# First stage of the last graph layer: node part over two steps, residual rows loaded apart, VectorE's order changed, indices three blocks ahead

## The diff under test

The node part of chunk n+2 is turned, copied, made hidden and rectified in step n; what follows is done in step n for chunk n+1 (turning back, product) and chunk n (layernorm). The residual rows get a tile and a load of their own, `res`. VectorE weighs block n+1 first in its step and scans before it scales. The index tile is written three blocks ahead instead of two. The product of the two slots of a block lies in two banks instead of halves of one.

```diff
+        xn, res, h_out = ([ph.sb(f"{n}{s}", [P, R, D]) ...
-        turn_b, mix_b = bank[0:2], bank[2]
+        turn_b, mix_b = bank[0:2], (bank[2], bank[7])
...
# SyncE
             def load_x(n, i, s):
                 if not fresh(n):
-                    sp.wait_ge(n_used, n - 1)
                     sp.wait_ge(node.turned, n - 1)
...
+            def load_res(n, i, s):
+                if not fresh(n):
+                    sp.wait_ge(n_used, n - 1)
+                    hold(sp, ph.passed)
+                sp.dma_start(flat(res[s][:]), table_rows(st["x3_tab"], first_node(st, n) + RUN)).then_inc(res_in[s], 16)
             def step(n, i, s, first, last):
+                if there(n + 3, BLOCKS):
+                    load_x(*ahead(n, i, s, 3))
                 if there(n + 2, BLOCKS):
-                    load_x(*ahead(n, i, s, 2))
                     load_same(*ahead(n, i, s, 2))
                     load_own(*ahead(n, i, s, 2))
+                    load_res(*ahead(n, i, s, 2))
...
# VectorE
-                dve.wait_ge(x_in[s], 16 * (i + 1))
-                nc.vector.tensor_tensor(node.v[s][:], node.v[s][:], xn[s][:], ALU.add).then_inc(n_used, 1)
+                dve.wait_ge(res_in[s], 16 * (i + 1))
+                nc.vector.tensor_tensor(node.v[s][:], node.v[s][:], res[s][:], ALU.add).then_inc(n_used, 1)
...
             def step(n, i, s, first, last):
                 more = there(n + 1, BLOCKS)
+                if more:
+                    weigh(*ahead(n, i, s, 1))
                 n_reduce(n)
                 if more:
-                    weigh(*ahead(n, i, s, 1))
+                    add_up(*ahead(n, i, s, 1))
                 n_scale(n, i, s)
                 if more:
-                    add_up(*ahead(n, i, s, 1))
                     n_add(*ahead(n, i, s, 1))
...
# ScalarE
             def step(n, i, s, first, last):
                 more = there(n + 1, BLOCKS)
+                if more:
+                    put_share(*ahead(n, i, s, 1))
+                if there(n + 3, BLOCKS):
+                    index(*ahead(n, i, s, 3))
+                if more:
+                    n_keep(*ahead(n, i, s, 1))
+                n_root(n)
                 if there(n + 2, BLOCKS):
-                    index(*ahead(n, i, s, 2))
+                    n_copy(n + 2)
+                    n_relu(n + 2)
                 if more:
-                    node.copy(act, n + 1, node_turn)
-                    put_share(*ahead(n, i, s, 1))
-                n_root(n)
-                soften(n, i, s)
-                if more:
-                    n_relu(n + 1)
-                    n_keep(*ahead(n, i, s, 1))
+                    soften(*ahead(n, i, s, 1))
                     n_squares(*ahead(n, i, s, 1))
...
# TensorE
             def step(n, i, s, first, last):
                 more = there(n + 1, BLOCKS)
                 if more:
-                    n_turn(*ahead(n, i, s, 1))
-                mix(n, i, s)
-                if more:
-                    n_hide(n + 1)
-                    turn(*ahead(n, i, s, 1))
                     n_back(n + 1)
                     n_multiply(n + 1)
+                    turn(*ahead(n, i, s, 1))
+                if there(n + 2, BLOCKS):
+                    n_turn(*ahead(n, i, s, 2))
+                    n_hide(n + 2)
+                if more:
+                    mix(*ahead(n, i, s, 1))
...
```

More of the change, by code:

```diff
@@ L3425, in sage_first @@
         src_i = [ph.sb(f"src_i{s}", [P, G], I32) for s in (0, 1)]
-        xn, h_out = ([ph.sb(f"{n}{s}", [P, R, D]) for s in (0, 1)] for n in ("xn", "h_out"))
+        xn, res, h_out = ([ph.sb(f"{n}{s}", [P, R, D]) for s in (0, 1)] for n in ("xn", "res", "h_out"))
         h_t, square = ph.sb("h_t", [P, BLOCK]), ph.sb("square", [P, R, D])
@@ L3433, in sage_first @@
              "squared reduced rooted n_chain")
-        gathered, same_in, own_in, stored, x_in, h_stored = ([ph.sem(f"{n}{s}") for s in (0, 1)] for n in (
-            "gathered", "same_in", "own_in", "stored", "x_in", "h_stored"))
+        gathered, same_in, own_in, stored, x_in, res_in, h_stored = ([ph.sem(f"{n}{s}") for s in (0, 1)] for n in (
+            "gathered", "same_in", "own_in", "stored", "x_in", "res_in", "h_stored"))
         block = ph.ctx.enter_context(nc.Block())
-        turn_b, mix_b = bank[0:2], bank[2]
+        turn_b, mix_b = bank[0:2], (bank[2], bank[7])
         node_turn, node_hidden, node_rows, node_out = bank[3:7]
@@ L3488, in _ @@
                 load_own(s, 0, s)
+                load_res(s, 0, s)
+            load_x(2, 1, 0)
             over_pairs(sp, BLOCKS, step)
@@ L3601, in soften @@
                     act.wait_ge(stored[s], 16 * i)
-                nc.scalar.activation(out[s][:], mix_b[:, s * G * D:(s + 1) * G * D].rearrange("p (t d) -> p t d", d=D),
-                                     ACT.Relu).then_inc(finished, 1)
+                nc.scalar.activation(out[s][:], mix_b[s][:, 0:G * D].rearrange("p (t d) -> p t d", d=D), ACT.Relu).then_inc(finished, 1)
             def n_relu(n):
@@ L3628, in n_root, with n_copy @@
                 nc.scalar.activation(root[:], var[:], ACT.Sqrt, scale=1.0 / D, bias=st["eps"][:]).then_inc(rooted, 1)
+            def n_copy(n):
+                act.wait_ge(node.turned, n + 1)
+                if not fresh(n, 1):
+                    act.wait_ge(hidden, n)
+                nc.scalar.activation(node.rows_t[:], node_turn[:], ACT.Copy).then_inc(node.copied, 1)
             def step(n, i, s, first, last):
                 more = there(n + 1, BLOCKS)
+                if more:
[5 more added lines that the diff above has]
+                n_root(n)
                 if there(n + 2, BLOCKS):
-                    index(*ahead(n, i, s, 2))
+                    n_copy(n + 2)
+                    n_relu(n + 2)
                 if more:
-                    node.copy(act, n + 1, node_turn)
-                    put_share(*ahead(n, i, s, 1))
-                n_root(n)
-                soften(n, i, s)
-                if more:
-                    n_relu(n + 1)
-                    n_keep(*ahead(n, i, s, 1))
+                    soften(*ahead(n, i, s, 1))
                     n_squares(*ahead(n, i, s, 1))
@@ L3646, in _ @@
             put_share(0, 0, 0)
-            node.copy(act, 0, node_turn)
+            index(2, 1, 0)
+            n_copy(0)
             n_relu(0)
             n_keep(0, 0, 0)
+            n_copy(1)
+            n_relu(1)
+            soften(0, 0, 0)
             n_squares(0, 0, 0)
@@ L3668, in mix @@
                 for q in range(G):
-                    k = (s * G + q) * D
-                    ins = nc.tensor.matmul(mix_b[:, k:k + D], run_t[s][:, q * P:(q + 1) * P], st["w_run"][0][0:K, :],
+                    ins = nc.tensor.matmul(mix_b[s][:, q * D:(q + 1) * D], run_t[s][:, q * P:(q + 1) * P], st["w_run"][0][0:K, :],
                                            start=True, stop=True)
@@ L3703, in step @@
                 if more:
-                    n_turn(*ahead(n, i, s, 1))
-                mix(n, i, s)
-                if more:
-                    n_hide(n + 1)
-                    turn(*ahead(n, i, s, 1))
                     n_back(n + 1)
                     n_multiply(n + 1)
+                    turn(*ahead(n, i, s, 1))
[4 more added lines that the diff above has]
+                    mix(*ahead(n, i, s, 1))
             n_turn(0, 0, 0)
             n_hide(0)
-            turn(0, 0, 0)
             n_back(0)
             n_multiply(0)
+            turn(0, 0, 0)
+            n_turn(1, 0, 1)
+            n_hide(1)
+            mix(0, 0, 0)
             over_pairs(pe, BLOCKS, step)
```

## The computation

```python
def _wsage_conv(x, src, dst, ew, lin_w, lin_b, W):
    w = _segment_softmax(ew, dst, n)
    h = x @ lin_w.T + lin_b
    agg = segment_sum(w[:, None] * h[src], dst)
    agg = agg / max(count, 1)[:, None]
    return agg @ W
src = concatenate([edge_src, arange(n)]); dst = concatenate([edge_dst, arange(n)])   # self loops
h = relu(_wsage_conv(x, src, dst, ew, lin1_w, lin1_b, W1))
out = _wsage_conv(h, src, dst, ew, lin2_w, lin2_b, W2)
...
x = _layernorm(x + out)
```

## Where the time went without the edit

| what | value |
|---|---|
| time, median of 3 | 7837.56 us |
| profiled execution, its time / its span | 7855.39 us / 7853.6 us |
| busy in the span | PE 52%, VectorE 67%, ScalarE 49%, GpSimd 65% |
| the changed stage in the trace | about 6056 to 6830 us |
| DMA in all | 784.67 MB, mean 100 GB/s |

### One profiled run, no edit

How to read it: one execution, slowest core, us unless ns; L and a number is a source line. 1 busy time by engine, 2 the same in 40 slices (tenths; PEclk the granted TensorE clock), 3 DMA queues, 4 the chain that set the end, 5 groups by cost and what they waited for, 6 DMA issues and landing times. The chain is left out here.

```text
span 7853.6 us, 106860 instructions
## 1 busy us (share of the span) xinstructions
PE 4057.0 (52%) x17071; PEld 2876.6 (37%) x17071; DVE 5255.9 (67%) x10055; ACT 3826.2 (49%) x10108; POOL 5136.2 (65%) x5069
## 2 busy tenths in 40 slices
PE   1000677774255557656665665666665777622222
PEld 1000455553133335434444443333332555422222
DVE  5212788888599977768878886777776666533333
ACT  0000566664299973238866665666665444311110
POOL 0675677775677437777756665777776555577777
PEclk9999888886577765766667776666666777755555
DMA  1122344443244435445545553222221555422222
GB/s 44 20 24 40 119 145 146 146 145 102 62 131 133 122 98 121 117 109 135 135 121 139 137 136 96 55 56 55 55 56 51 169 172 168 144 61 61 59 57 55
DMA packets 941414, 784.67 MB, mean 100 GB/s; under 512 B 538844, under 2 KB 686540, under 8 KB 940982
## 3 DMA queue, kind: packets, MB, share of 16 engines
q1 hardware_dynamic: 784536, 603.05, 25.9%
q0 software_dynamic: 156800, 180.84, 11.3%
HBM read 499.87 MB, written 294.03 MB: 101 GB/s over the span
## 5 line engine op out<-in xcount | busy, mean ns | idle before, releaser
L1007 POOL DMA_INDIRECT sa_ends<-x_tab,sa_src_i x392 | 401.6, 1024 | 368.5 <-ACT sa_src_i L3589 271.6
L1007 POOL DMA_INDIRECT ka_two<-pairs,ka_pair_i x392 | 370.1, 944 | 285.0 <-ACT ka_pair_i L748 170.6
L1007 POOL DMA_INDIRECT ab_two<-att_rows,ab_pair_i x392 | 398.5, 1017 | 233.4 <-issue 160.7
L3071 POOL DMA_INDIRECT x_tab<-ab_out,ab_put_i x392 | 452.1, 1153 | 135.8 <-issue 135.8
L1618 POOL DMA_INDIRECT x_tab<-mb_run,mb_put_i x392 | 400.7, 1022 | 205.8 <-issue 95.3
L1007 POOL DMA_INDIRECT ga_ends<-x_tab,ga_src_i x392 | 426.1, 1087 | 139.4 <-issue 108.5
L1007 POOL DMA_INDIRECT gb_ends<-h_tab,gb_src_i x392 | 403.2, 1029 | 173.6 <-issue 107.9
L1007 POOL DMA_INDIRECT aa_ends<-x_tab,aa_src_i x392 | 387.2, 988 | 190.2 <-issue 104.8
L3935 PE MATMUL bank<-ident,sb_pay 128*65 128x128 f32 x392 | 109.3, 433 | 741.1 <-DVE sb_pay L3822 741.1
L1007 POOL DMA_INDIRECT ma_ends<-in_x,ma_dst_i x392 | 412.4, 1052 | 119.5 <-issue 112.2
L1007 POOL DMA_INDIRECT ma_ends<-in_x,ma_src_i x392 | 393.1, 1003 | 135.0 <-issue 127.0
(11 more groups left out here) (609 smaller groups left out, 16410.8 us busy)
## 6 DMA issues: line engine op xcount, KB each, us to landing
att_rows<-aa_term SPq DMA_DIRECT2D x98, 268.0 KB
x_tab<-ma_wide SPq DMA_DIRECT2D x98, 264.0 KB
ma_xn<-in_x SPq DMA_DIRECT2D x98, 256.0 KB
h_tab<-ma_h_out SPq DMA_DIRECT2D x98, 256.0 KB
x_tab<-ma_z_out SPq DMA_DIRECT2D x98, 256.0 KB
mb_l_x<-x_tab SPq DMA_DIRECT2D x98, 256.0 KB, 2.9
mb_l_res<-x_tab SPq DMA_DIRECT2D x98, 256.0 KB, 3.0
x_tab<-mb_l_out SPq DMA_DIRECT2D x98, 256.0 KB, 2.1
```

The costliest lines, as they stand in the source:

```text
L1007: nc.gpsimd.indirect_dma_start(dst, None, table, bass.IndirectOffsetOnAxis(ap=index[:, q:q + 1], axis=0)).then_inc(sem, 16)
L3071: nc.gpsimd.indirect_dma_start(st["x3_tab"], bass.IndirectOffsetOnAxis(ap=put_i[s][:, q:q + 1], axis=0), out[s][:, q, :], None, bounds_che ...
```

## Forecast, written ahead of the run

A two-step loop bounds the stage before, TensorE's program order after: 5.8 + 0.9 = 6.7 us a block, taken as 6.4. Saving (7.8 - 6.4) x 97 = 136 us gives 7702 us, range 7655 to 7765.

## On the chip

Change in run time: -2.3%.

The kernel takes 7659.4 us (median of 4 runs, 7654.2 to 7668.4) against 7840.1 us before (4 runs): ratio 0.9771, 95% interval 0.9754 to 0.9788, 181 us saved.

A forecast was written before the change was run, and what follows sets the result against it.

The forecast's parts named there:

- The loop as the bound: Index copy behind squares, gathers, weighing: 9.1 us, then 5.5 us back; 14.7 for two blocks, 7.3 a block, broken by change.
- the split takes the node part off one step's path: Splitting the node part takes turn, copy, hide and rectify off the path of one step; no separate size given.
- The next bound: TensorE in program order: 5.8 us work plus about 0.9 us copy wait, 6.7 us a block, taken as 6.4.
- The added residual load has slack: Residual load raises DMA share from 0.54 to some 0.75 at the new pace, with a step of slack per load.
- Slower by a falling clock: Packed TensorE order, clock towards 0.50: 5.8 us grows to about 7.4, 8.3 a block, 7886 us; slower, chance 0.05.

## Review

### Why the prediction was right, and where its sum was off

The forecast was 136 us saved, 7702 us; it is 181 us, 7659 us, inside the range near its lower end.

**The main cause.** A loop over two steps set the pace before: index copy behind the squares, four gathers, landing, weighing, and so on to the next squares. Writing the index tile three blocks ahead breaks it. Put into the kernel before by itself that saves 83 us (7753.3 us, pace 7.79 to 6.84 us a block). The rest, 94 us between 7753.3 and 7659.4, comes from VectorE's new order and the split of the node part together: with indices ahead and the split but the old order the kernel took 7753.1 us, with indices ahead and the new order but no split 7745.2 us, with both 7659.4 us. Neither is worth more than about 8 us without the other, and those 8 lie within the intervals. Each one alone only moves a wait of 1.6 to 1.7 us a block: without the new order VectorE waits for the squares, without the split for the turned block. Nor are the two worth anything while the loop stands: with both of them and the indices two ahead the kernel took 7911.7 us, 75 us more than the kernel before. "The split" is here the node part over two steps with the new orders of ScalarE and TensorE, the residual load and the second bank for the mixed rows; these were not separated.

**The loop as the bound: right, with its way back sized too short.** The prediction read 9.1 us from index copy to weighing and 5.5 us from weighing to the copy two blocks on, 7.3 us a block. Read from one round of the kernel before, with the weighing at 6413.87 us and the copy at 6420.77, the way back takes 6.9 us: the 5.5 left out waits inside a step, 1.3 us for the node product above all. That makes 16.0 us for this round, 8.0 us a block, where 7.79 is the mean. VectorE's wait for gathered rows was 57 of 226 us before, 0.64 us a block; breaking the loop saved 0.95, since the waits inside a step also fell, from 1.9 to 1.6 us a block.

**That the split takes the node part off one step's path: right, with a condition the prediction did not state.** It needs VectorE's new order, as the runs named under the main cause show.

**The next bound: wrong, and its work is the term that was mis-sized.** The prediction put TensorE's program order behind the loop, 5.8 us of work plus 0.9 us of waiting for a copy, 6.7 us a block, and took 6.4. The pace is 5.73. TensorE's work was counted at the granted clock of before, 0.78. After the change TensorE rests less (busy 0.83 of the steady part instead of 0.75), the granted clock in the steady part is 0.99, so nearly always the 2.4 GHz level, and its busy time falls from 5.8 to 415.59 / 88 = 4.7 us a block. The Trainium skill, "TensorE: Matmul & The Clock Gate", Part 1, says that the throttled state is the default and activity releases it; the trace agrees, 0.78 to 0.99. Its wait for the copy is 0.7 us a block, in the steady part after (total us, times, longest):

```profile
PE bank L3701 <- ACT sa_n_rows_t L3643: 60.4, 88, 0.7
```

So the forecast's own sum comes to 4.7 + 0.7 = 5.4 us, which is less than the pace: TensorE's order is close behind, but most of what VectorE still waits for, 23 of 32 us in 88 steps, is rows that come late, which the next paragraph is on. The missing term, (6.4 - 5.73) x 97 = 65 us, is more than the 45 us between forecast and result. The paces come from the profiled executions, where the stage lost 199.5 us and the medians differ by 181: of these 19 us, 12 come from the profiled executions, which took 15 us more than the median before and 3 us more after, and 7 lie ahead of the stage's first weighing. That the result fell inside the range, near its lower end, is in part luck: the range was put around a bound that does not hold.

**The added residual load has slack: wrong.** The prediction took a DMA share of 0.75 and a step of slack for each load. Its own scaling gives more: 0.54 x 7.8 / 6.4 for the pace, times 1.2 for the added bytes (1.31 to 1.57 MB a block), is 0.79, and 0.88 at the pace of 5.73. Measured is 0.92 in the steady part. With the residual loads left out for all but two chunks the stage is 28 us shorter, while a VectorE step shortened by 0.47 us a block gave nothing that can be told apart. The change pays for the split with traffic that brings the loads of a block's own rows late. They have less than a step of slack, for SyncE issues them behind the store of the scaled rows, in one step read 4.6 us before use and 5.8 us after their slot was free. Which of the two, traffic or place, is cheaper to mend was not run.

**Slower by a falling clock: did not come.** The clock rose. The direction is real, though: in the run with the indices two ahead the stage's clock was 0.71, and in the steps read the two matmuls of the hidden layer took 2.07 us, where they take 1.12 us in most steps of the changed kernel. The forecast's growth of TensorE's work from 5.8 to 7.4 us towards a clock of 0.50 has no working; scaled by the clock alone, down to 0.50, it would be 9.0.

### What to carry to other kernels

A wait's share in the profile does not price the loop that it belongs to: follow a tile from the instruction that releases its index or buffer to its use, count the steps that the round takes, and divide. A step can have to be freed of all its waits at once: here reordering one engine or splitting one chain alone only moved some 1.6 us of idle time to another operand, and both together removed it. Count TensorE's work at the clock that the denser step will have, not at the one it has. When a stage is to run a quarter faster, scale the DMA share with the pace and add the new bytes before calling a new load free, and look at what the load stands behind on the engine that issues it.

### What the runs showed of the hardware that was not expected

DMA began to hold the stage below a share of 1.0: at 0.92 and 277 GB/s the loads of a block's own rows came late in 29 of 88 steps, without the residual loads, at 0.81 and 244 GB/s, in none of 74. The share alone does not decide it: with VectorE's residual add cut short it was 0.90, and they came late in 54 of 70 steps, where VectorE's step was 0.47 us shorter. The shares of the two queues in the steady part of the changed kernel:

```profile
q1 hardware_dynamic: 116653, 127.03, 78.4%
q0 software_dynamic: 11272, 11.57, 13.2%
```

The gathers move 11.57 of 138.6 MB, a twelfth, and take a seventh of the busy time. The Trainium skill, "Trainium Kernel Development and Optimization", Key Constraints, says that DMAs issued from all queues run on the same 16 DMA engines and interleave. No run here shows on which engine a packet ran; the view counts both shares against the same 16 engines, and they add up to 91.6%, the 0.92 of the windows.

The stage's mean granted clock, from the first to the last weighing, was the higher the less time a block took, over all runs: 0.71 at 8.48 us a block, 0.78 at 7.79, 0.87 to 0.91 at 6.8 to 6.9, 0.96 at 5.80, 0.98 at 5.73, 0.99 at 5.44. So a faster stage also had faster matmuls, and a slower one slower ones.
